# A recommender tower: one more group of embedding fields is looked up by one-hot matmuls in the second chunk, and its gather is left out

### What is the reference?

```python
e = jnp.stack([tbl_0[ids[:, 0]], ..., tbl_39[ids[:, 39]]], axis=1)      # 2048 x 40 x 32, f32
vi, vj = e[:, I, :], e[:, J, :]                                        # all 780 pairs i < j
z = jnp.einsum('bke,kef,bkf->bk', vi, W, vj)                           # W: 780 x 32 x 32
h = jnp.concatenate([z, dense_ctx], axis=1)                            # 780 + 16
h = jnp.maximum(h @ W_top1 + b_top1, 0.0)                              # 796 -> 512
h = jnp.maximum(h @ W_top2 + b_top2, 0.0)                              # 512 -> 256
y = h @ W_top3                                                         # 256 -> 1
```

### What does the change do?

`HOT` becomes [4, 4, 3, 3]: in the second chunk the fourth group (four fields of 1250 rows, ten blocks of 128 rows) is looked up and no longer gathered, so over the four chunks 26 groups are gathered where it was 27, and 14 are looked up where it was 13. The order of all steps is laid out anew. Nothing else is changed; the lists of items, ids and one-hots follow from `HOT`.

```diff
-HOT = [4, 3, 3, 3]
+HOT = [4, 4, 3, 3]
...
 ORDER = """
-ppipphpopoopphpOpophopipohhpooOphohhhhhohpohhopopohOphhphohooppopoophophhOoppphhhoopphhoophogOhoohOphgorhhohoh
-gthOhrhOOgrhgrgrghOohgrrohgOhrOghrtgOhrgthrgrhgrgOrOgrhoOgOhhgrhoOgOrrgrgthrOgOhrOgrgohhgrtrhgrhOghhgoOrrOghrO
...
-1grrgtr1g1rgt1rg11gr1gr1g1rgr1grrg1rg1t1gr1gr1grr1gr1gr1g11gtr1gr1g1rgrrg1rgr1g1trg11grrtg22g2rgr2g2rgrrg2rg2t
-2g1rgrrgr1g11gr3g3rgr1grrg11gr1gr1g1rgrrg11grrg11gr1gr1r11r11111111112222222233
+ppipppopoppohpphOoophiphpooohOopohhhoohohpppphhOoopoophhphOpoothopphhpphoohhoohhhhphOhphoopohghohpopOohghroOhh
+hhgorhhgOrgrghthgrOrgOrgoOrhOghrghOhgrgohrgrrgOOthrgrhOgorhghrOOOOgrgthhgrhgroOrghhohgrhOgrorghoOhrOgOhhghtrgh
...
+rrgr2g22gr2g2rgrrg1rgr1grgrg1trgr1g11g1rg33rgr1gr1gr1tg11rg1trgr1gr11tgrrg11gr1grrg1rg1rg1rg1rg1rg1rg11gr1grrg
+r2gr2gr2gr2tg22g2rgrrgr2tg11g1rgr1grrg1rg11g1rg3r3gr1g1rg1rgr1gr1g1rgr1gr1r11111r11111112222222233
 """
```

More of the change, by code:

```diff
@@ L158 @@
 ORDER = """
-ppipphpopoopphpOpophopipohhpooOphohhhhhohpohhopopohOphhphohooppopoophophhOoppphhhoopphhoophogOhoohOphgorhhohoh
-gthOhrhOOgrhgrgrghOohgrrohgOhrOghrtgOhrgthrgrhgrgOrOgrhoOgOhhgrhoOgOrrgrgthrOgOhrOgrgohhgrtrhgrhOghhgoOrrOghrO
[L161 to L164, removed]
-1grrgtr1g1rgt1rg11gr1gr1g1rgr1grrg1rg1t1gr1gr1grr1gr1gr1g11gtr1gr1g1rgrrg1rgr1g1trg11grrtg22g2rgr2g2rgrrg2rg2t
-2g1rgrrgr1g11gr3g3rgr1grrg11gr1gr1g1rgrrg11grrg11gr1gr1r11r11111111112222222233
+ppipppopoppohpphOoophiphpooohOopohhhoohohpppphhOoopoophphpOpoothopphhpphoohhoohhhhphOhphoopohghohpopOohghroOhh
+hhgorhhgOrgrghthgrOrgrOgoOrhOghrghOhgrgohrgrrgOOthrgrhOgorhghrOOOOgrgthhgrhgroOrghhohgrhOgrorghoOhrOgOhhghtrgh
+rgrhoghhrOOogrhgrOghrogOhhorgrrhtgOhhgOorrOOghrghhohgrorgOhrghhOghrgrrgrhOghOrghrogOrhg11go1or1g1rgr1g1Orgr1gt
+1rrg1trg11g11rgrohgOrhhgrhgoOOrhghrrgtOhrghrhghrgOO1Or1gr1g1trOg11g1rghrhgroOohgrhhrhotOgOhhrgrhghrOg1rgr1g11g
+o1t1rgO1rgtr2rgr2Og22g2r2grrg22ghrgOhrghrghOrgrrohghrOghOrghOrg11o1tgr1g11rgrrgrt1Og11rgtr1g1rg1rg11grhgOrhgrO
+hgoOhhrghrhgrOroghhhogrrO1tgr1gr1Ogr1g11Ogr1ghrghrghOrgrhhrooOghrgOohrhgrhthg11tg1rg1rtg11gr1rg3rg3rgrrgr2g22g
+rrgr2g22gr2g2rgrrg1rgr1grgrg1trgr1g11g1rg33rgr1gr1gr1tg11rg1trgr1gr11tgrrg11gr1grrg1rg1rg1rg1rg1rg1rg11gr1grrg
+r2gr2gr2gr2tg22g2rgrrgr2tg11g1rgr1grrg1rg11g1rg3r3gr1g1rg1rgr1gr1g1rgr1gr1r11111r11111112222222233
 """
```

### What did one profiled run look like?

One profiled execution on the slowest core, in us unless ns is written; L12 is line 12 of the kernel. 1 busy time (PEld: TensorE's weight loads), 2 busy tenths in 40 slices (PEclk: granted clock), 3 DMA queues, 4 the chain that ended last, 5 costly groups with the idle time before them and its releaser, 6 DMA issues.

```text
span 639.1 us, 16805 instructions
## 1 busy us (share of the span) xinstructions
PE 616.0 (96%) x7296; PEld 159.6 (25%) x7296; DVE 525.8 (82%) x496; ACT 305.2 (48%) x231; POOL 415.0 (65%) x436
## 2 busy tenths in 40 slices
PE   4769999999999999999999999999999999999998
PEld 1322222222222222222222222322222222222222
DVE  5688999999887888888887888888888788888841
ACT  6569998999835759505755457500100000000102
POOL 5777777777777777777777777777777777300000
PEclk9889999999999999999999999999999999999999
DMA  6933132103231220302040302102131301102000
GB/s 220 374 112 95 31 96 73 40 14 97 68 80 30 48 66 13 98 14 64 17 130 16 79 16 54 23 16 60 22 90 20 82 14 32 41 1 52 3 2 0
DMA packets 29721, 38.38 MB, mean 60 GB/s; under 512 B 10992, under 2 KB 18816, under 8 KB 29392
## 3 DMA queue, kind: packets, MB, share of 16 engines
q1 hardware_dynamic: 14112, 24.80, 13.2%
q0 software_dynamic: 13824, 7.11, 6.5%
q10 hardware_dynamic: 1712, 5.41, 2.2%
HBM read 21.48 MB, written 0.07 MB: 34 GB/s over the span
## 4 chain that ended last, share of the span: by engine, by line
PE 88%; ACT 5%; DMA 3%; issue 3%; DVE 1%; ACTq 0%; SPq 0%; DVEq 0%
PE t_ps L811 30%; PE z_ps L835 27%; PE x_ps L854 14%; PE x_ps L775 10%; PE x_ps L867 3%; ACT one_hot L593 3%; PE t_ps L854 2%; DMA hot_ids<-ids_half 1%; DMA hot_sb<-hot_ids 1%; ACT one_hot L596 1%; PE t_ps L867 1%; ACT tables L569 0%; DMA prod<-idx_lay 0%; DVE prod L696 0%; PE t_ps L759 0%
## 5 line engine op out<-in xcount | busy, mean ns | idle before, releaser
L696 DVE TENSOR_TENSOR prod<-t_ps,e_t 128x1024 f32<-128x1024 f32 x392 | 458.2, 1213 | 79.6 <-PE t_ps L811 66.5
L544 POOL DMA_INDIRECT rows<-cold_tables,idx x432 | 414.8, 960 | 135.6 <-issue 131.4
L811 PE MATMUL t_ps<-e_t,w_sb 32*64 32x512 f32 x3120 | 221.5, 613 | 0.0
L835 PE MATMUL z_ps<-prod,select 128*32 128x512 f32 x1560 | 201.9, 599 | 0.6 <-ACT z_sb L631 0.4
L593 ACT ACTIVATE one_hot<-hot_sb,row_number 128x2048 bf16<-128x2048 f16 (+1 forms) x69 | 130.0, 1884 | 20.1 <-PE x_ps L775 12.9
L596 ACT ACTIVATE one_hot<-one_hot 128x2048 bf16<-128x2048 bf16 (+1 forms) x69 | 124.2, 1800 | 2.2
L854 PE MATMUL x_ps<-z_sb,w_sb 128*32 128x512 f32 x800 | 101.3, 597 | 0.0
L775 PE MATMUL x_ps<-one_hot,tables 128*32 128x512 bf16 x1194 | 82.0, 387 | 6.9 <-ACT one_hot L596 3.7
L811 PEld LDWEIGHTS t_ps<-e_t,w_sb 32*64 32x64 f32 x3120 | 47.5, 129 | 147.8 <-DVE prod L696 89.8
L835 PEld LDWEIGHTS z_ps<-prod,select 128*32 128x32 f32 x1560 | 39.7, 109 | 126.6 <-issue 56.4
L631 ACT COPY z_sb<-z_ps 128x512 f32<-128x512 f32 x28 | 16.3, 584 | 104.4 <-PE z_ps L835 87.3
(11 more groups left out here) (29 smaller groups left out, 74.6 us busy)
## 6 DMA issues: line engine op xcount, KB each, us to landing
e_t<-e_t SPq DMA_DIRECT2D x64, 128.0 KB
e_t<-e_t SPq DMA_DIRECT2D x112, 64.0 KB
rows<-cold_tables,idx POOLq DMA_INDIRECT x432
hot_sb<-hot_ids SPq DMA_DIRECT2D x11, 512.0 KB
w_sb<-w_lay ACTq DMA_DIRECT2D x1, 1792.0 KB
z_sb<-hot_tables SPq DMA_DIRECT2D x4, 320.0 KB, 5.3
w_sb<-w_lay ACTq DMA_DIRECT2D x1, 1152.0 KB, 8.5
w_sb<-w_lay ACTq DMA_DIRECT2D x1, 896.0 KB, 5.9
```

Source lines behind the costliest of these rows:

```text
L544: pool.indirect_dma_start(out=rows[:, slot, span, :], out_offset=None, in_=table, in_offset=bass.IndirectOffsetOnAxis(ap=idx[:, n, span:sp ...
L696: nc.vector.tensor_tensor(prod[:, u % PROD_SLOTS, 0:banks, :], t_ps[:, at:at + banks, :], by, ALU.mult).then_inc(mult_done, 1)
L811: mm = nc.tensor.matmul(t_ps[cols, at + n, :], w_sb[part, b, cols], e_t[part, e_slot(k, of[side]), :], start=True, stop=True)
L835: mm = nc.tensor.matmul(z_ps[E * q:E * q + E, :], select[:, E - PER - PER * s:2 * E - PER - PER * s], prod[:, (u + q // 2) % PROD_SLOTS, q ...
```

### What were the times without the change?

| | before |
|---|---|
| time, median of 3 | 642.51 us (641.27 to 642.68) |
| profiled execution: time, span | 641.04 us, 639.1 us |
| TensorE busy (PE) | 616.0 us, 96% |
| VectorE busy (DVE) | 525.8 us, 82% |
| GpSimd busy (POOL) | 415.0 us, 65% |
| ScalarE busy (ACT) | 305.2 us, 48% |
| indirect gathers | 432 |
| mean granted clock of TensorE | 0.994 |

### What was predicted before the run?

The prediction took TensorE to bound the kernel after the start: 641.3 to 642.7 us plus 6.9 to 8.4 for the lookups, about 650, less an estimated 1 to 3 from the new order. It put down 648.5 us, range 643.5 to 652.

### Faster or slower?

The kernel needs nearly the same time, 0.48% more.

| | before | after |
|---|---|---|
| time, median | 642.01 us (8 runs, 641.27 to 642.68) | 645.13 us (8 runs, 644.27 to 645.62) |
| ratio to before | | 1.0048, 95% interval 1.0037 to 1.0059 |
| profiled execution: time, span | 641.04 us, 639.1 us | 645.37 us, 643.6 us |
| TensorE busy | 616.0 us | 620.8 us |
| VectorE busy | 525.8 us | 531.4 us |

The change made the kernel 3.1 us slower. The way was forecast, the size was not: 6 us had been forecast. The profiled execution of before lies 1.0 us under its median, that of after 0.2 us over its own, so the two spans stand 4.5 us apart and the medians 3.1.

The account below looks back on a forecast made before the run.

Parts of the forecast that it names:

- TensorE sets the time: After the start, 64 to 600 us: matmuls fill every stretch almost wholly (64.00 of 64.00 us), other engines less.
- the added lookups make the kernel slower: Whole kernel: 120 bf16 matmuls are added on TensorE, nothing taken from it; slower by over 0.2% got chance 0.77.
- the spared gathers and the transpose bring nothing: GpSimd and VectorE: 16 gathers of some 1.25 us each and one transpose of 0.70 us are off the path.
- The price of the lookups: TensorE, added group: 120 matmuls cost 8.4 us at 0.070 us each, or 6.9 us by back-to-back matmuls.
- What the new order gives back: Only where TensorE idles, 19.5 us in the first 64 us and 4 us at the end: 1 to 3 us off.
- the sum itself: Whole kernel: 641.3 to 642.7 plus 6.9 to 8.4, about 650 us; 1 to 3 us off; 648.5 us predicted.
- room for the one-hots: VectorE or ScalarE: both have room for the ten added one-hots; VectorE is busy 54.93 of 64 us.

### Why the direction was right and the size wrong

**The main cause.** The kernel became 3.1 us slower because the added group of lookups puts 120 matmuls on TensorE, which shows no wait from 64 to 640 us. The group is looked up in ten blocks of 12 matmuls; at 0.66 us from the start of a block to the start of the next step they are 6.6 us. Of these, about 3.4 us came back by two things in the new order. About 1.9 us came from the first 58 us: with only the old first 117 letters of the order string put back into the changed kernel it stood 5.0 us above the kernel before (ratio 1.0078, 1.0065 to 1.0090) and not 3.1 (1.0048, 1.0037 to 1.0059). About 1.5 us came from fewer and shorter waits behind the start, most of them for VectorE's products inside t_ps steps (in a t_ps step TensorE writes t_ps for one pair of groups, and VectorE then multiplies it with e_t, which frees its place): between 58 and 186 us twelve t_ps steps together lasted 3.85 us over the usual 1.04 us each before (0.4 of it was a wait for ScalarE), and seven lasted 2.35 us over it after. Between places at which both kernels have done the same steps the traces show the same: 71.34 us and not 71.91 from about 58 to 130 us, and 5.7 us more and not 6.6 from there to the end. 6.6 - 1.5 = 5.1 us fits the 5.0 us measured with the old start, and the 5.1 us by which the traces differ from letter 117 to the end (580.65 and 585.79 us).

That sum says where TensorE's time went. It doesn't say that fewer matmuls would have cost less: with 80 of the 120 left out, the changed kernel was no faster (645.58 us), because the group's one-hots then set the pace. The group's matmuls and its one-hots each fill that stretch.

**That TensorE sets the time and that the added lookups make the kernel slower: right, but not for TensorE alone.** The steps in the middle follow each other without idle time in the changed kernel, and with one wait of 0.4 us, near 99 us, in the kernel before; nothing was taken from TensorE. Near 150 us two other engines are at their limit too, as told below.

**That the spared gathers and the transpose bring nothing: right for the gathers.** With the 16 gathers alone left out, the kernel before took 641.57 us against 641.64 (ratio 0.9987 to 1.0005). The transpose, 0.70 us of VectorE, was left out by itself in no run.

**The price of the lookups, 6.9 to 8.4 us: somewhat too high.** The 8.4 came from busy time divided by matmuls, 15.49 us for 222, or 0.84 us for a block of 12. Busy time counts the overlap of a step's last matmuls with the next step for both: a block is shown busy for 0.83 us, but the next step starts after 0.66 us, so ten take 6.6 us. The error is 0.3 to 1.8 us.

**What the new order gives back, 1 to 3 us: too low, and looked for in one place only.** This is the step that failed, and the largest of three errors of the sum. It was said that the order could give back only where TensorE stands idle in the profile, in the first 64 us and in the last 4, since from 64 us on its busy time is almost whole. The start did give about 1.9 us, within what was put down. But 1.5 us more came from behind the start, for which nothing was put down, and only 0.4 us of it shows as idle time. The other 1.1 us are hidden: a t_ps step that has to wait for VectorE stretches from 1.04 to 1.41 us with no idle time between matmuls. The sum with measured terms is 642.0 + 6.6 - 1.9 - 1.5 = 645.2 us, against 645.13 measured and 648.5 forecast. With the 1.0 us that the start gave in the kernel before, in place of 1.9, it would be 646.1.

Of the 3.4 us between forecast and measurement, some 1.4 are this give-back (3.4 us for the 2 in the middle of what was put down), some 1.0 the price of the lookups (6.6 for the middle of 6.9 to 8.4), and 0.9 lay in the sum itself: its middle is 649.6 less 2, so 647.6 us, and 648.5 was put down. The measured 645.13 lies inside the stated range of 643.5 to 652, but the change is half of what was forecast.

**What the forecast didn't see: near 150 us three engines are at their limit together.** From 128 to 160 us the trace of before shows VectorE busy 29.89 and ScalarE 30.50 of 32 us. The forecast read its stretches from 256 us on, where VectorE is busy 54.93 of 64 us, and said of both engines that they had room for the one-hots. Near 150 us the group found room only in an order that was laid out anew. The same group set into the old order in a plain pattern cost 20.7 us (ratio 1.0323), with 10.9 us of waits for one-hots of ScalarE; no other layout in the old order was tried. The other way round, 80 of the 120 matmuls taken out again won nothing (645.58 us), for TensorE then waited 1.87 us at one stroke for a one-hot; and without the group's matmuls and one-hots, in the new order, the kernel still took 643.22 us, since VectorE's products set the pace of the steps left there: t_ps steps waited 4.4 us more than in the changed kernel. So 6.6 us is what the matmuls take of TensorE, and not what leaving them out of this order would give. How the old steps could be laid out best without the group is known only from the kernel before.

**What stays open.** Why the new start is 1 to 1.9 us faster is shown only as far as the exchange goes (1.0 us in the kernel before, 1.9 in the changed one). Its waits are other ones, and their sum is about the same (19.6 us, and 19.4 with the old start in the changed kernel).

### What carries over to other kernels?

Where one engine is full, added work on it costs its time from step to step, which is read between the starts of neighbouring steps and not from busy time divided by instructions. A busy share of 100% on TensorE doesn't show that no time is lost: compare the times at which two kernels reach a place of equal work, or one step's length with the length of its like. Where two or three engines are full in the same stretch, the price of a piece of work depends on what it is laid beside. Here, putting the group in cost 5.1 us behind the start with a new order and 20.7 us without one, and taking it out of the new order gave back 2.4 us.

### What did the hardware show beyond that?

A step that stands ahead of a t_ps step lasts some 0.1 us longer: a lookup block took 0.66 us ahead of a z_ps step and 0.77 ahead of a t_ps step, and a step of eight f32 matmul records 0.88 us (441.52 to 442.40 in the trace of before) and 0.97 us ahead of a t_ps step (442.40 to 443.37).

The granted clock fell to half, 1.2 GHz, for a short stretch once or twice in the start, where TensorE had paused (in the changed kernel it waited 4.28 us and began again at 24.72 us; the clock was 0.59 of full speed from 24 to 28 us). From 24 to 40 us the granted clock was 0.79 on average in the profiled execution of before and 0.89 in that of the changed kernel. But with the old start put into the changed kernel it was 0.89 as well, and that kernel was slower in the start all the same, so the gain of the start is not put down to the clock. That a part of it is the clock's isn't ruled out, since the slow stretch lies elsewhere: with the old start put into the changed kernel from 36 to 40 us, where the clock was 0.57 and TensorE was busy all 4 us, in the changed kernel itself from 24 to 28 us, where TensorE was busy 3.28 of 4.
